# Minima that begin from the null key's logit, and a new order on all engines

## What was changed

`maxima` goes. The fused add and minimum of each head begins from that head's null logit, a column of `nnl` in SBUF, and not from the constant 3e38, and its result goes to `nm` in SBUF and not to the first column of its PSUM bank. So the first score of an image now waits for the null logits. The null logits of all heads are made by one subtraction instead of two. The projection waits for the first half of the outputs, and before its fifth matmul for the second half. The order of PE, ACT, DVE and POOL is rewritten in the step and in the parts before and after it (those are left out below).

```diff
@@ -555,30 +555,31 @@
                 if not live(m):
                     return
                 pe.wait_ge(c_oT[0], m + 1)
-                pe.wait_ge(c_oT[1], m + 1)
                 if later(m):
                     pe.wait_ge(c_out, m)
                 else:
                     pe.wait_ge(one["a_xnT"], NG)
                 for c in range(PAIRS):
+                    if c == PAIRS // 2:
+                        pe.wait_ge(c_oT[1], m + 1)
                     last = mm(PB[:, 0:H], oT[:, m % 2, c, :], wo[:, c, :], start=(c == 0), stop=(c == PAIRS - 1))
                 last.then_inc(t_out, 1)
 
             def step(n):
+                queries(n, 1)
+                keys_values(n)
+                probs_T(n - 2, 3)
                 queries(n, 0)
-                values(n - 2, 0)
-                queries(n, 1)
-                probs_T(n - 2, 3)
+                values(n - 2, 1)
                 scores(n - 1, 1)
-                values(n - 2, 1)
-                keys_values(n)
                 probs_T(n - 1, 0)
                 project(n - 2)
                 queries_T(n, 0)
                 keys_T(n)
+                probs_T(n - 1, 1)
                 queries_T(n, 1)
-                probs_T(n - 1, 1)
                 scores(n, 0)
+                values(n - 1, 0)
                 probs_T(n - 1, 2)
...
@@ -904,24 +905,24 @@
                 fn(olin[:], PB[:, 0:H], ACT.Identity, scale=onw[:, 4:5], bias=nmr[:, 0:1]).then_inc(c_out, 1)
 
             def step(n):
+                exps(n - 1, 0)
+                squared_queries(n, 1)
                 output(n - 3)
-                queries_T(n - 1, 1)
+                null_probs(n - 1, 0)
                 squared_queries(n, 0)
-                exps(n - 1, 0)
-                null_probs(n - 1, 0)
-                squared_queries(n, 1)
-                outputs_T(n - 2, 0)
+                outputs_T(n - 2, 1)
+                keys_values(n)
                 exps(n - 1, 1)
-                keys_values(n)
-                outputs_T(n - 2, 1)
                 norm_seeds(n)
                 exps(n - 1, 2)
                 unit_keys(n)
-                null_probs(n - 1, 1)
                 queries_T(n, 0)
                 keys_T(n)
+                null_probs(n - 1, 1)
+                exps(n - 1, 3)
+                queries_T(n, 1)
                 output_seed(n - 2)
-                exps(n - 1, 3)
+                outputs_T(n - 1, 0)
...
@@ -1279,20 +1280,13 @@
                     dve.wait_ge(c_exp[g], m)
                 else:
                     dve.wait_ge(one["a_bias"], g + 1)
+                dve.wait_ge(e_nl, 2 * m + 2)
                 for i in range(HG):
                     h = HG * g + i
                     last = v.tensor_tensor_reduce(ssb[:, g, i, :], SB[g % 2][:, i * T:(i + 1) * T],
-                                                  bias[:, h, :], 1.0, 3e38, ALU.add, ALU.min, SB[g % 2][:, i * T:i * T + 1])
-                last.then_inc(e_s[g], 1)
-
-            def maxima(m, g):
-
-                if not live(m):
-                    return
-                hs = slice(HG * g, HG * g + HG)
-                dve.wait_ge(e_s[g], m + 1)
-                dve.wait_ge(e_nl, 2 * m + 2)
-                v.tensor_tensor(nm[:, m % 2, hs], SB[g % 2][:].rearrange("p (i t) -> p t i", t=T)[:, 0], nnl[:, m % 2, hs], ALU.min).then_inc(e_nm[g], 1)
+                                                  bias[:, h, :], 1.0, nnl[:, m % 2, h:h + 1], ALU.add, ALU.min,
+                                                  nm[:, m % 2, h:h + 1])
+                last.then_inc(e_nm[g], 1)
 
             def sums(m, g):
...
@@ -1388,12 +1382,10 @@
                 if older(m):
                     dve.wait_ge(g_pnd[0], m - 1)
                     dve.wait_ge(g_pnd[1], m - 1)
-                order = "p (G i r) -> p G r i"
-                for G in range(2):
-                    last = v.tensor_tensor(nnl[:, m % 2, :].rearrange("p (G r i) -> p G r i", G=2, r=2)[:, G],
-                                           nnt[:].rearrange(order, G=2, r=2)[:, G],
-                                           nullb.rearrange(order, G=2, r=2)[:, G], ALU.subtract)
-                last.then_inc(e_nl, 1)
+                by_group = "p (G i r) -> p G r i"
+                v.tensor_tensor(nnl[:, m % 2, :].rearrange("p (G r i) -> p G r i", G=2, r=2),
+                                nnt[:].rearrange(by_group, G=2, r=2), nullb.rearrange(by_group, G=2, r=2),
+                                ALU.subtract).then_inc(e_nl, 1)
...
@@ -1410,39 +1402,35 @@
                 v.bn_aggr(omv[:], ost[:]).then_inc(e_st, 1)
 
             def step(n):
-                sums(n - 2, 3)
-                biased_null_logits(n - 1)
-                inverse_sums(n - 2, 3)
-                maxima(n - 1, 0)
                 probs_T(n - 2, 2)
                 biased_scores(n - 1, 1)
-                maxima(n - 1, 1)
+                probs_T(n - 2, 3)
+                query_norms(n, 1)
+                sums(n - 1, 0)
                 query_norms(n, 0)
-                probs_T(n - 2, 3)
-                sums(n - 1, 0)
-                query_norms(n, 1)
                 inverse_sums(n - 1, 0)
-                biased_scores(n - 1, 3)
+                key_norm(n)
+                scaled_norms(n)
                 biased_scores(n - 1, 2)
+                probs_T(n - 1, 0)
+                inverse_norms(n, 1)
                 sums(n - 1, 1)
-                key_norm(n)
-                maxima(n - 1, 2)
-                scaled_norms(n)
-                probs_T(n - 1, 0)
+                inverse_norms(n, 2)
                 inverse_sums(n - 1, 1)
-                inverse_norms(n, 1)
-                inverse_norms(n, 2)
                 inverse_norms(n, 3)
-                maxima(n - 1, 3)
                 unit_queries(n, 0)
                 unit_queries(n, 1)
+                biased_scores(n - 1, 3)
                 output_sums(n - 2)
+                probs_T(n - 1, 1)
                 sums(n - 1, 2)
                 output_variance(n - 2)
                 inverse_sums(n - 1, 2)
-                probs_T(n - 1, 1)
                 null_logits(n)
+                biased_null_logits(n)
                 biased_scores(n, 0)
+                sums(n - 1, 3)
+                inverse_sums(n - 1, 3)
...
@@ -1747,24 +1715,24 @@
                                  ALU.add).then_inc(g_o, 1)
 
             def step(n):
-                value_differences(n - 2)
+                normalised_probs(n - 2, 3)
+                output_scale(n - 3)
+                null_shifts(n - 1, 0)
                 output(n - 3)
-                normalised_probs(n - 2, 3)
-                null_shifts(n - 1, 0)
                 normalised_probs(n - 1, 0)
+                normalised_probs(n - 1, 1)
+                value_differences(n - 1)
                 null_shifts(n - 1, 1)
-                normalised_probs(n - 1, 1)
                 output_variance(n - 2)
                 normalised_probs(n - 1, 2)
-                output_scale(n - 2)
-
+
+            value_differences(0)
+            null_shifts(0, 0)
```

More of the change, by code:

```diff
@@ L187, in build @@
         c_pT = each("c_pT", HGS)
-        e_s, e_dn, e_rd, e_pn = each("e_s", HGS), each("e_dn", HGS), each("e_rd", HGS), each("e_pn", HGS)
+        e_dn, e_rd, e_pn = each("e_dn", HGS), each("e_rd", HGS), each("e_pn", HGS)
         e_nm, e_sq, e_qh = each("e_nm", HGS), each("e_sq", 2), each("e_qh", 2)
@@ L607, in _ @@
             normalised_T(0)
-            biases(0)
+            normalised_T(1)
             queries(0, 1)
@@ L611, in _ @@
             keys_values(0)
+            biases(0)
             biases(1)
             biases(2)
-            normalised_T(1)
             biases(3)
@@ L620, in _ @@
             scores(0, 0)
+            queries(1, 0)
             queries(1, 1)
-            queries(1, 0)
+            normalised_T(2)
             scores(0, 1)
-            normalised_T(2)
             queries_T(1, 0)
+            keys_T(1)
             probs_T(0, 0)
-            keys_T(1)
-            queries_T(1, 1)
             scores(1, 0)
@@ L631, in _ @@
             queries(2, 0)
-            queries(2, 1)
+            queries_T(1, 1)
             values(0, 0)
             probs_T(0, 2)
+            queries(2, 1)
             scores(1, 1)
+            keys_values(2)
             probs_T(0, 3)
-            keys_values(2)
+            values(0, 1)
             normalised_T(3)
-            values(0, 1)
             probs_T(1, 0)
@@ L643, in _ @@
             keys_T(2)
+            probs_T(1, 1)
             queries_T(2, 1)
-            probs_T(1, 1)
-            keys_values(3)
             scores(2, 0)
-            queries(3, 0)
             queries(3, 1)
@@ L651, in _ @@
             values(1, 0)
+            queries(3, 0)
             probs_T(1, 3)
@@ L654, in _ @@
             values(1, 1)
+            keys_values(3)
+            project(1)
             probs_T(2, 0)
-            project(1)
             queries_T(3, 0)
             keys_T(3)
```

(227 more changed lines are left out.)

## The computation

```python
q = l2norm(q) * q_scale
k = l2norm(k) * k_scale            # k and v begin with the null key and value
sim = jnp.einsum('bhid,bjd->bhij', q, k) * SCALE
sim = sim + attn_bias              # one bias per head and distance, one per head for the null key
sim = jnp.where(causal, neg, sim)
sim = jnp.where(m, sim, neg)
attn = jax.nn.softmax(sim, axis=-1)
out = jnp.einsum('bhij,bjd->bhid', attn, v)
...
return ln(out @ Wout, g_out)
```

## The kernel as it stood

| | before |
|---|---|
| median of 3 runs (lowest to highest) | 309.38 us (309.09 to 309.73) |
| the profiled execution, its span | 308.63 us, 306.7 us |
| TensorE busy (granted clock, mean) | 273.0 us, 89% (0.997) |
| VectorE busy | 246.6 us, 80% |
| ScalarE busy | 213.4 us, 70% |
| GpSimd busy | 143.7 us, 47% |
| bias and minimum of one head (VectorE, 256 of them) | 315 ns |
| chain that ended last | PE 67%, DVE 18%, issue 8% |

### One profiled run, no edit

One profiled execution on the slowest core, in us unless ns is written; L12 is line 12 of the kernel. 1 busy time (PEld: TensorE's weight loads), 2 busy tenths in 40 slices (PEclk: granted clock), 3 DMA queues, 4 the chain that ended last, 5 costly groups with the idle time before them and its releaser, 6 DMA issues.

```text
span 306.7 us, 7195 instructions
## 1 busy us (share of the span) xinstructions
PE 273.0 (89%) x1910; PEld 182.6 (60%) x1910; DVE 246.6 (80%) x1157; ACT 213.4 (70%) x823; POOL 143.7 (47%) x270
## 2 busy tenths in 40 slices
PE   2999989999969898999999999999999999998761
PEld 1745546657446665675766756667675766756541
DVE  2459878698889989989898898989889898879730
ACT  2132313223689888988988989898988988987841
POOL 0406054775114345554636455373554636435662
PEclk9999999999999999999999999999999999999998
DMA  7549385050000000000000000000000000000000
GB/s 180 130 107 235 93 187 137 4 138 0 0 3 0 4 1 9 12 3 10 0 11 13 0 12 1 12 10 0 13 0 11 2 11 10 3 0 3 10 10 17
DMA packets 13643, 10.73 MB, mean 35 GB/s; under 512 B 3850, under 2 KB 12706, under 8 KB 13220
## 3 DMA queue, kind: packets, MB, share of 16 engines
q1 hardware_dynamic: 11204, 9.63, 12.7%
q10 hardware_dynamic: 2400, 0.66, 1.0%
HBM read 9.16 MB, written 1.13 MB: 34 GB/s over the span
## 4 chain that ended last, share of the span: by engine, by line
PE 67%; DVE 18%; issue 8%; ACT 2%; POOL 2%; DMA 1%; SPq 0%; POOLq 0%; DVEq 0%; ACTq 0%
PE bk L480 10%; PE bk L513 9%; PE bk L494 8%; PE bq L525 8%; PE bk L564 7%; PE bq L544 5%; PE bq L386 4%; PE bk L368 4%; PE bk L371 4%; DVE ssb L1284 3%; PE bk L475 3%; DVE bk L1284 2%; PE bk L536 2%; DMA cond<-in_cond 1%; DVE qh L1371 1%
## 5 line engine op out<-in xcount | busy, mean ns | idle before, releaser
L804 ACT ACTIVATE pr<-ssb,nm 128x128 f32<-128x128 f32 x256 | 98.8, 389 | 1.1 <-DVE nm L1295 1.1
L1711 POOL TENSOR_TENSOR pr<-pr,rden 128x512 f32<-128x512 f32 x64 | 66.6, 1040 | 37.6 <-DVE rden L1313 37.5
L1284 DVE CUSTOM_DVE_ANT_0 ssb<-bk,bias 128x128 f32<-128x128 f32 x256 | 65.3, 315 | 9.6 <-PE bk L480 9.4
L1321 DVE COPY pT<-bk 128x512 f32<-128x512 f32 x64 | 44.1, 689 | 9.5 <-PE bk L494 9.3
L804 ACT ACTIVATION_READ_ACCUMULATOR pr<-ssb,nm 128x1 f32 x256 | 48.5, 189 | 0.0
L494 PE MATMUL bk<-const,pr 128*128 128x128 f32 x256 | 40.0, 279 | 1.2 <-POOL pr L1711 1.1
L564 PE MATMUL bk<-wo,oT 128*128 128x128 f32 x256 | 32.4, 280 | 7.8 <-issue 6.9
L513 PE MATMUL bk<-pT,kvs 128*64 128x256 f32 x256 | 34.7, 390 | 3.5 <-DVE pT L1321 2.5
L480 PE MATMUL bk<-kT,qT 64*128 64x128 f32 x512 | 37.2, 285 | 0.0
L564 PEld LDWEIGHTS bk<-wo,oT 128*128 128x128 f32 x256 | 29.8, 192 | 11.2 <-issue 11.1
L494 PEld LDWEIGHTS bk<-const,pr 128*128 128x128 f32 x256 | 28.4, 140 | 13.0 <-POOL pr L1711 7.5
(11 more groups left out here) (174 smaller groups left out, 469.0 us busy)
## 6 DMA issues: line engine op xcount, KB each, us to landing
cb<-coef_scratch SPq DMA_DIRECT2D x6, 512.0 KB, 6.5
xa<-in_x SPq DMA_DIRECT2D x4, 256.0 KB, 5.7
cb<-coef_scratch SPq DMA_DIRECT2D x4, 256.0 KB, 4.6
biasr<-relbias_scratch SPq DMA_DIRECT2D x4, 256.0 KB, 4.1
out<-ores SPq DMA_DIRECT2D x16, 64.0 KB, 1.5
wq<-in_L_cond_Wq SPq DMA_DIRECT2D x1, 512.0 KB, 5.1
wo<-in_L_cond_Wout SPq DMA_DIRECT2D x1, 512.0 KB, 6.1
rows<-in_p_rows SPq DMA_DIRECT2D x1, 304.0 KB, 5.1
```

The lines of the kernel that those rows point to most:

```text
L804: last = fn(pr[:, g, i, :], ssb[:, g, i, :], ACT.Exp, scale=-1.0, bias=nm[:, m % 2, h:h + 1], accum_out=rsum[:, m % 2, h:h + 1])
L1284: last = v.tensor_tensor_reduce(ssb[:, g, i, :], SB[g % 2][:, i * T:(i + 1) * T], bias[:, h, :], 1.0, 3e38, ALU.add, ALU.min, SB[g % 2][:, ...
L1321: v.tensor_copy(pT[:, g, :], PTB[:]).then_inc(c_pT[g], 1)
L1711: g_.tensor_tensor(pr[:, g], pr[:, g], by_head, ALU.mult).then_inc(e_pn[g], 1)
```

## On the chip

The kernel now needs 2.9% more time.

The changed kernel takes 318.75 us (median of 4 runs, 317.20 to 319.87), the kernel before 309.26 us beside it: a ratio of 1.0294 with a 95% interval of 1.0261 to 1.0327. The profiled execution has a span of 315.9 us for 306.7 us.

A forecast was written before the change was run, and what follows sets the result against it. TensorE was taken to set the pace with little slack, so only its waiting could be won: half of 11 x 0.6 = 6.6 us, 3.3 us, plus about 1 us, 309.4 - 4.3 = 305.1 us; predicted 305.0 us, range 301.5 to 309.0.

The forecast's parts named there:

- the chains "end earlier": Repeated step: chains such as score, minimum, exponential, sum, inverse, transposition end earlier, and the projection starts on its first half of outputs.
- about 0.6 us of waiting per image: TensorE in the repeated part: an image costs 13.16 us, about 12.56 us matmul work and 0.6 us waiting, which can be won.
- the four maxima: VectorE, each image: four maxima of 158 ns go, 0.63 us, and the wait between the last score and each maximum.
- its sum over eleven steps: Repeated steps: ceiling of 11 x 0.6 = 6.6 us from TensorE's waiting, of which half, 3.3 us, was expected.
- one of two null-logit subtractions: VectorE, each image: one of two subtractions of 272 ns goes, saving at most 0.27 us.
- adverse case: Minimum starting from an SBUF column costs 16 scores some 0.1 us each; VectorE becomes pacer, near 313 us; slower: chance 0.16.
- The expected 4.3 us: Whole kernel: total gain expected, 3.3 us from the repeated steps and about 1 us from first images and end.
- 1 us more: First images and the end, which are less dense: about 1 us gained beyond the repeated steps.

## Afterwards

### Why the prediction was wrong

The prediction said 305.0 us; the change made the kernel slower, 318.75 us for 309.26 us.

**The main cause.** VectorE instructions that read two operands from SBUF stood still until a GpSimd instruction that had begun before them was over, and the change moved them under GpSimd's scalings of the probabilities, each 1.04 us long. In ten of the eleven repeated images the key norm took 0.71 us instead of 0.22 us (0.53 us in the first); it is on the chain from one image to the next, and an image went from 13.16 to 13.67 us. With one of its operands read from PSUM and nothing else changed, the key norm took 0.23 us under the same scaling, an image 13.20 us, and the ratio to the kernel before fell from 1.029 to 1.017. The other part sits in the new opening, where a key norm, a normalisation and other two-operand instructions stood still too and the first projection started 3.85 us later; with the key norm mended and the old opening back, 1.005 was left.

**What was put at nothing: the step that failed.** The prediction let the chains "end earlier" and priced only that; the new order of the engines, which the change brings with it, has no term in its sum, and what an earlier end sets off on another engine has none either. Both cost time. In the changed kernel VectorE's new order puts the key norm right behind the inverse sums that release a scaling: GpSimd began it at 202.52 us, as soon as these were there, and the key norm, which had to wait for ScalarE's copy of the keys, began at 202.93 us, under it. In the kernel before it stood behind two more groups of scores, at 210.68 us, after the scaling of 208.71 to 209.75 us. In both kernels the trace names the inverse sums as what released that scaling, and no maximum held it back, so this stall comes from the order; the new order with the old maxima was not run.

**What bounds the kernel: right for the kernel before, not for the changed one.** TensorE set the pace of the repeated part with about 0.6 us of waiting per image, and the prediction took that waiting for what could be won. The idle time before the projection, most of it without a releaser in the profile, did go: from 7.8 to 0.8 us over all images. But TensorE's idle time before the transposition of the queries rose from 4.3 to 17.5 us: the chain of an image now runs for about 5 us through ScalarE and VectorE, and a stall of 0.5 us on VectorE came through whole.

**What the removal itself sets off.** The prediction counted the four maxima as VectorE's work and a wait. But GpSimd's order had a null shift (minima less null logits) that waited for the last maximum of an image, and with it the scaling behind it; so in the kernel before the scaling began at 212.76 us, just after VectorE's Newton instructions, which make the inverse norms of queries and key (the last from 212.22 us, 0.18 us long). With the maxima taken out of the kernel before and its order kept, GpSimd started as soon as the inverse sums were there, a Newton instruction took 1.05 us instead of 0.18 us, an image 14.18 us, and the kernel 322.68 us. Moving the release of GpSimd behind the Newton instructions brought this to 312.73 us. The reverse holds as well: the kernel before, with only GpSimd's null shift and scaling swapped, so that it no longer waited for the maximum, took 319.56 us.

**The sizes.** The prediction let the schedule repeat from the second image on; by the projections of the kernel before it does so from the third (13.1 to 13.3 us each; the two steps ahead of it are 13.3 and 14.1 us), which leaves its sum over eleven steps as it is. It took one of two null-logit subtractions, at most 0.27 us, for saved. In the kernel before the pair took 0.51 us in most repeated images, beside a GpSimd product (both from 191.05 us, the product 0.48 us long), and 0.23 us in one where no GpSimd instruction ran beside it (204.20 us); the single one takes 0.17 us. So about 0.33 us went in most images: the kernel before had such a stall too, and the change removed it. Its adverse case let a start from an SBUF column cost 0.1 us per score, 1.6 us per image, and end near 313 us. A score that starts so follows its predecessor after 0.27 us instead of 0.25 us, which makes some 0.3 us per image; that case named a slower end, but by a mechanism that the runs don't bear out, for with the new minima in the old order and GpSimd released later the SBUF start was there too and the kernel took 312.73 us, with an image at 13.25 us.

**The expected 4.3 us.** The prediction expected half of TensorE's waiting in the repeated images, 3.3 us, and 1 us more. This gain did not show even where the stalls were mostly gone: 0.5% slower than the kernel before with both repairs (the key norm from PSUM and the old opening), 0.8% slower in the old order with GpSimd released later. With both repairs the wait before the projection was gone (0.0 us for 7.8 us in all), but TensorE's wait for the unit queries was 11.9 us for 4.3 us, and the key norm, which now comes early in VectorE's order, waited 5.2 us in all for ScalarE's copy of the keys and values, for 0.2 us in the kernel before: what was won at one place was lost at another. In the old order the wait before the projection stayed (8.0 us). Stalls were left in both, as 0.35 us instead of 0.15 us for a sum in each image of the one, and 0.48 us instead of 0.18 us for a Newton instruction among the first images of the other. Whether the new minima gain anything in an order without such overlaps and waits was not tried and stays open. Of the opening's 3.85 us, 2.1 us came back with the old opening for most of the execution; how these divide between stalls and order stays open too. With the old opening alone, and the key norm still slow, the time was 318.40 us, a ratio of 1.0275 that is not told apart from 1.0294.

### What to carry to other kernels

Before you take a wait or an instruction away, look at what it holds back on other engines: here a maximum of 0.16 us kept GpSimd off VectorE's two-operand instructions, and that was worth 9 to 10 us (319.56 us for 310.14 us with GpSimd let in, 312.73 us for 322.68 us with it kept off again). In the trace, compare the mean time of instructions that the diff did not touch; a small one that has become three to six times as long, and that ends with a GpSimd instruction, is this stall. Two remedies were measured here: take one operand from PSUM, or release GpSimd only after the short chain is done.

### What was not expected of the hardware

A VectorE instruction that is held beside GpSimd is not slowed down, it stops: with the new minima in the old order, a Newton instruction on 17 elements took 1.05 us, about the rest of a scaling of 1.04 us that had begun 0.02 us earlier. The Trainium skill says this in "SBUF — State Buffer", section "Who interferes with whom": a VectorE instruction with two SBUF inputs contends with a GpSimd instruction that reads SBUF, and whichever comes first holds the shared ports until it ends. The traces agree, with 0.71 us for the key norm with two SBUF operands and 0.23 us with one at the same place. Scores, which read PSUM, a bias in SBUF and now a start column in SBUF, were not held: at 212.52 us one took 0.34 us under a scaling that ran to 212.88 us, as any other.

A scalar operation with one SBUF operand was held too: the scaled norms took 0.29 us instead of 0.18 us with the key norm read from PSUM, and 0.79 us at 117.72 us of the kernel before, each time until GpSimd's scaling ended. The same section of the Trainium skill names that operation, `tensor_scalar`, among those which can enter modes with both ports and so contend, when their operands meet its conditions.

TensorE's granted clock was 0.65 in 94 to 98 us of the changed kernel, a mean between its two levels (1.2 and 2.4 GHz), behind a stretch in which TensorE was busy for 0.86 of 4 us; there 16 score matmuls took 1.60 us of the chain, for 1.09 us later. With the new minima in the old order, and with the inverse sums moved later in the repeated step, the first 100 us have the same order and TensorE was busy for 2.09 of 4 us in 90 to 94 us in both; the clock in 94 to 98 us was 1.00 in the one and 0.67 in the other. Part of the spread between executions may come from there.
